# Moving the softmax chain of a graph attention layer by one unit of matrix work

### What does this kernel compute?

```python
def gat_layer(x, W, a_src, a_dst, bias, src, dst, heads, out_c, concat):
    n = x.shape[0]
    h = (x @ W).reshape(n, heads, out_c)
    al_s = jnp.einsum('nhc,hc->nh', h, a_src)
    al_d = jnp.einsum('nhc,hc->nh', h, a_dst)
    e = jax.nn.leaky_relu(al_s[src] + al_d[dst], NEG_SLOPE)
    m = jax.ops.segment_max(e, dst, num_segments=n)
    ex = jnp.exp(e - m[dst])
    z = jax.ops.segment_sum(ex, dst, num_segments=n)
    alpha = ex / (z[dst] + 1e-16)
    out = jax.ops.segment_sum(h[src] * alpha[:, :, None], dst, num_segments=n)
    ...
    return out + bias
...
h = jax.nn.elu(gat_layer(x, W1, a_src1, a_dst1, b1, src, dst, heads=8, out_c=96, concat=True))
out = gat_layer(h, W2, a_src2, a_dst2, b2, src, dst, heads=1, out_c=768, concat=False)
```

### What does the change do?

Everything from `logits` to `columns` moves back by one unit: `logits` of g+2 stands behind unit 2 where it stood behind unit 1, `softmax_max` behind 3 (2), the exponential at 5 (4), `softmax_sum` behind 5 (4), `back` behind 6 (5). The logit columns on VectorE, which stood at the head of the group, stand at unit 2. `columns` stood behind the rows of unit 6 and now stands ahead of those of unit 7, behind that unit's `low`. On ScalarE the four scalings come ahead of the copy of the decay; both stay at 7. No operation is added, dropped or changed in size, and gather and turns stay where they are.

```diff
--- before.py
+++ after.py
@@ -1358,11 +1358,11 @@
                 for u in range(8):
                     if nxt and 1 <= u <= KC:
                         high(g + 1, 1 - w, u - 1)
-                    if chain and u == 4:
+                    if chain and u == 5:
                         exps(g + 2)
                     if chain and u == 7:
+                        weigh(g + 2, w)
                         decay_copy(g + 2, w)
-                        weigh(g + 2, w)
                 if isinstance(g, int) and g == 0:
                     for kk in range(KC):
                         act.activation(s["f1"][:, 0, kk, :].rearrange("p (m h r) -> p m h r", h=EXPERTS, r=HR),
@@ -1471,21 +1471,21 @@
             dve.wait_ge(bias_in, 16)
 
             def body(g, w, nxt, chain):
-                if chain:
-                    logit_columns(g + 2, w)
                 for u in range(8):
+                    if chain and u == 2:
+                        logit_columns(g + 2, w)
                     if nxt and 2 <= u <= KC + 1:
                         low(g + 1, 1 - w, u - 2)
                     if nxt and 1 <= u <= KC:
                         scan_chunk(g + 1, 1 - w, u - 1)
+                    if chain and u == 7:
+                        columns(g + 2, w)
                     unit_rows(g, w, u)
                     if chain:
-                        if u == 2:
+                        if u == 3:
                             softmax_max(g + 2, w)
-                        if u == 4:
+                        if u == 5:
                             softmax_sum(g + 2)
-                        if u == 6:
-                            columns(g + 2, w)
                         if u == 7:
                             reciprocals(g + 2, w)
 
@@ -1547,9 +1547,9 @@
                     unit(g, w, u)
                     if nxt and u < KC:
                         turn(g + 1, 1 - w, u)
-                    if chain and u == 1:
+                    if chain and u == 2:
                         logits(g + 2, w)
-                    if chain and u == 5:
+                    if chain and u == 6:
                         back(g + 2)
 
             groups(pe, body)
```

### Where does the old version spend its time?

One profiled execution on the slowest core, in us unless ns is written; L12 is line 12 of the kernel. 1 busy time (PEld: TensorE's weight loads), 2 busy tenths in 40 slices (PEclk: granted clock), 3 DMA queues, 4 the chain that ended last, 5 costly groups with the idle time before them and its releaser, 6 DMA issues. The chain is left out here.

```text
span 1792.6 us, 25949 instructions
## 1 busy us (share of the span) xinstructions
PE 1594.0 (89%) x8452; PEld 1296.9 (72%) x8452; DVE 1083.9 (60%) x2311; ACT 651.6 (36%) x1116; POOL 700.3 (39%) x807
## 2 busy tenths in 40 slices
PE   8778367999999993799899975999999999999999
PEld 4333246777777783588889974888888888888887
DVE  5573258777777662565575625656656655666663
ACT  4455234544444431233223203323433432342341
POOL 5133368655566203143223004344344334334430
PEclk9889588999999996799999996999999999999999
DMA  9424102322222513123223123453354344335331
GB/s 265 95 82 124 46 11 66 105 72 71 72 71 72 89 42 98 56 80 103 101 79 105 72 88 109 130 182 111 114 166 141 113 142 167 105 124 179 118 106 71
DMA packets 100146, 185.59 MB, mean 104 GB/s; under 512 B 28112, under 2 KB 59138, under 8 KB 99956
## 3 DMA queue, kind: packets, MB, share of 16 engines
q1 hardware_dynamic: 78964, 105.87, 18.1%
q0 software_dynamic: 21120, 78.93, 15.6%
HBM read 121.54 MB, written 63.21 MB: 103 GB/s over the span
## 5 line engine op out<-in xcount | busy, mean ns | idle before, releaser
L1972 PE MATMUL f_p_row<-w1s,f_hs 128*128 128x384 f32 x1440 | 289.0, 340 | 0.0
L1134 PE MATMUL a_p_h<-a_xt,w1s 128*128 128x512 f32 x1080 | 281.2, 411 | 0.0
L1531 PE MATMUL b_p_row<-w2s,b_xt 128*128 128x384 f32 x1440 | 274.5, 347 | 0.0
L1956 PE MATMUL f_p_h<-f_xt,w1s 128*128 128x512 f32 x1080 | 266.6, 398 | 0.0
L1531 PEld LDWEIGHTS b_p_row<-w2s,b_xt 128*128 128x128 f32 x1440 | 258.3, 195 | 6.5 <-issue 6.1
L1972 PEld LDWEIGHTS f_p_row<-w1s,f_hs 128*128 128x128 f32 x1440 | 254.1, 188 | 0.4 <-DVE f_hs L1863 0.3
L1134 PEld LDWEIGHTS a_p_h<-a_xt,w1s 128*128 128x128 f32 x1080 | 204.9, 196 | 43.2 <-issue 2.2
L1956 PEld LDWEIGHTS f_p_h<-f_xt,w1s 128*128 128x128 f32 x1080 | 200.6, 189 | 45.9 <-issue 0.3
L1682 POOL DMA_INDIRECT wraw<-layer,f_stage x80 | 86.3, 1079 | 224.7 <-PE f_p_t L1920 222.1
L1807 DVE TENSOR_TENSOR f_xt<-f_p_t,f_xt 128x384 fp32r<-128x384 f32 x160 | 88.5, 553 | 114.6 <-ACT f_xt L1720 114.3
L1694 POOL TENSOR_TENSOR f_x<-f_x,wraw 128x768 f32<-128x768 f32 x76 | 138.9, 1839 | 23.2 <-DMA f_x<-in_x_dram 22.9
(11 more groups left out here) (304 smaller groups left out, 2616.6 us busy)
## 6 DMA issues: line engine op xcount, KB each, us to landing
f_x<-in_x_dram SPq DMA_DIRECT2D x80, 384.0 KB, 5.4
out_dram<-f_res SPq DMA_DIRECT2D x80, 384.0 KB, 5.8
layer<-b_rows SPq DMA_DIRECT2D x40, 384.0 KB, 2.4
layer<-a_rows SPq DMA_DIRECT2D x50, 256.0 KB, 3.2
layer<-a_rows SPq DMA_DIRECT2D x10, 260.0 KB, 3.1
o_key<-in_dst_dram SPq DMA_DIRECT2D x1, 2500.0 KB, 15.4
o_both<-in_L_gnn_W_dram SPq DMA_DIRECT2D x6, 384.0 KB, 5.6
wraw<-in_L_gnn_W_dram SPq DMA_DIRECT2D x8, 288.0 KB, 28.2
```

Source lines behind the costliest of these rows:

```text
L1134: mm = pe.matmul(out, lhs(x), rhs(y), start=start and i == 0, stop=stop and i == 2, skip_group_check=True)
L1531: mm = pe.matmul(ROW[u % 4][:, 0:HALF], xt[:, w, x, kk, t * P:(t + 1) * P], w2s[:, y, kk, h * HALF:(h + 1) * HALF], start=kk == 0 and i == ...
L1956: mm = pe.matmul(H[(w + m) % 2][:], s["f1"][:, x, kk, m * P:(m + 1) * P], xt[:, w, y, kk, :], start=kk == 0 and i == 0, stop=kk == KC - 1 ...
L1972: mm = pe.matmul(ROW[u % 3][:, 0:HALF], hs[:, x, m, t * P:(t + 1) * P], s["f2"][:, y, m, cols], start=False, stop=m == FC - 1 and i == 2, ...
```

### What were the times without the change?

| | before |
|---|---|
| time, median of three runs | 1795.15 us |
| time of the profiled execution | 1794.35 us |
| its span | 1792.6 us |
| TensorE busy | 1594.0 us (89%) |
| TensorE busy in the second layer, 735 to 1070 us | 305.28 us of 335 us |
| VectorE busy there | 191.67 us |
| ScalarE busy there | 81.95 us |
| mean granted TensorE clock of the span | 0.938 of full speed |

### What did the forecast say?

The prediction took TensorE to bound the kernel, idle in the second layer only at two short waits per group. Its terms, 16 - 2.5 + 2.5 = 16 us saved, gave 1779 us, with a range of 1770 to 1790 us.

### Faster or slower?

Faster: a run takes 1.1% less time than it did.

The kernel after takes 1777.45 us, the median of five runs (1770.16 to 1783.67), against 1795.15 us (1792.92 to 1798.39). The ratio is 0.9893, with a 95% interval of 0.9864 to 0.9923: 19 us faster, between 14 and 24.

A forecast was written before the change was run, and what follows sets the result against it.

The forecast's parts named there:

- TensorE waits because the rows come 18 us after the gather's start, and it is there 2.4 us too early; one unit more (3.7 us) covers it: Second layer, TensorE's wait for the logit columns: nearly all of 18.7 us goes, some 2.5 us stays, removing about 16 us.
- the place of the transposes of the logits: TensorE in the second layer: moved back one unit, the transposes are reached 19.8 us after the gather's start, needing only 18.5.
- the wait ahead of the transposes back stays, at 9 to 10 us: TensorE's second wait, for the scan ending the softmax: 1.2 us a group, 9 to 10 us in 8 groups, against 7.1 before.
- The term for the granted clock: TensorE units running at a lower granted clock after a long wait become fewer, worth 2 to 3 us.
- The sum: Whole forecast saving: 16 us off the first wait, less 2.5, plus 2.5, together 16 us.
- The order on ScalarE: ScalarE's scalings at the group's end: they finish shortly before the next group's first turn.
- The feared way to slower: VectorE's sum 3 us or more late, scalings hold the first turn: 4.5 us lost per group, 1805 us; slower's chance 0.05.

### Why was the prediction right?

**Main cause.** Before, two engines came to the gathered rows too early: VectorE at the head of its group, and TensorE one unit before the rows were there. Moving both by one unit hides most of the gather's latency: TensorE's idle time in the layer fell from 25.9 to 13.0 us. Moving either one alone brings nothing that can be told from none. With only VectorE's logit columns moved, the time was 1.0008 of before (0.9987 to 1.0028); with only TensorE's transposes of the logits moved, 0.9978 (0.9952 to 1.0004); with both, and nothing else, 0.9908 (0.9886 to 0.9930); with the whole change, 0.9893 (0.9864 to 0.9923). The whole change without the move of VectorE's logit columns gave 0.9967 (0.9951 to 0.9984), a third of the gain. With the logits taken from a tile that is there from the start, and the old order kept, it was 0.9832 (0.9810 to 0.9855), with 5.5 us of idle time left, so the latency is what both stood for.

**The step "TensorE waits because the rows come 18 us after the gather's start, and it is there 2.4 us too early; one unit more (3.7 us) covers it": right.** TensorE's wait there fell from 18.7 us in seven groups to 4.1 us in one. 2.5 us had been forecast to remain; the first group kept 4.1 of its 6.1 us.

**The step that credited the gain to the place of the transposes of the logits: incomplete.** The forecast saw that VectorE stands 62.9 us for the rows and holds what follows, but it put no price on that and counted only TensorE's place. With the transposes moved alone, TensorE's wait for the logit columns vanished, and 11.8 us came up ahead of the turns and 9.2 us ahead of the transposes back: VectorE stood 57.9 us for the rows with the scan of the first chunk behind that wait, and the third turn needs this scan. The number came out right because the change moves both.

**The step "the wait ahead of the transposes back stays, at 9 to 10 us": right.** It was 7.1 us before and 8.3 after. The terms of the reason missed both ways and cancelled. From the landed rows to the end of the sum, VectorE was forecast to need some 17.2 us; in the group read after it took 18.1 us (903.64 to 921.78). The rows were forecast to land 1.3 us ahead of TensorE's transposes (19.8 against 18.5 us after the gather's start) and landed 2.9 us ahead (903.64 and 906.53). TensorE's own way from there to the transposes back, forecast at 14.6 us, took 14.5. With only the logit columns and the transposes of the logits moved and the rest of the chain left in place, this wait was 4.0 us, and the ratio 0.9908. So the moves of maximum, exponential, sum, transposes back and columns were not needed; these runs show no gain from them.

**The term for the granted clock, 2 to 3 us: too small for the profiled execution, and no fixed number.** Busy time in the layer fell by 6.1 us for the same matmuls (305.0 to 298.8), at a mean granted clock of 0.98 instead of 0.96. With the two moves alone it fell by 2.0 us, at 0.97. A run of the kernel after with ScalarE's two steps in the old order had 2 us less idle time and 10.9 us more busy time, at 0.94. The five runs of the kernel after spread over 13.5 us (1770.16 to 1783.67), and their mean granted clock goes the same way, from 0.944 in the fastest to 0.936 in the slowest.

**The sum.** Idle time of TensorE in the layer was forecast to fall by 18.7 + 7.1 - 2.5 - 9.6 = 13.7 us and fell by 12.9. With the clock that makes 16 us forecast, 19.1 in the layer by the profile, and 17.7 us between the medians. The 5.8 us that the profiled execution gained ahead of the layer's units come from instructions that the change does not touch. The forecast of 1779 us lies 1.6 us from the median, where single runs of the kernel after differ by up to 13.5 us; that closeness is luck, the idle time is not.

**The order on ScalarE** was forecast as enough, with the four scalings done shortly before the first turn. In the profile after they ended at 897.56 and the turn began at 898.72. With the old order put back no turn waited for them either, and the ratio was 0.9915 (0.9889 to 0.9941), which cannot be told from the whole change.

The feared way to slower, a sum 3 us late and turns held by the scalings, did not come: the longest wait ahead of the transposes back was 2.0 us.

### What carries over to other kernels?

When a transfer's latency is uncovered, list every engine that comes to its result, and what stands behind that wait on each: moving one consumer leaves the wait with the other or hands it on. Here neither of two moves alone gave a gain that could be told from none, and the pair gave 19 us (1792.02 to 1773.20). Place a wait where the engine would get there anyway, behind work that others need, rather than at the head of a loop body. And before comparing kernels by one profile, split the stage into idle and busy time: the idle part is the schedule, the busy part of an equal set of matmuls is the granted clock of that run.

### What did the runs show of the hardware?

**The same short gap leaves the clock up in one group and lowers it in another.** TensorE idled 0.9 us, ran eight one-column transposes and two matmuls on one partition, and then 36 full matmuls took 6.53 us in one group of the profile after and 8.10 us in one of the run with ScalarE's order put back. The granted clock over the two stretches was 1.00 and 0.81, so in the second it was partly at the lower of its two levels, 1.2 and 2.4 GHz. Within the second run, seven groups were slowed behind gaps of 0.88 to 0.91 us and one, behind 0.92 us, was not. The Trainium skill, "TensorE: Matmul & The Clock Gate", section "What's actually happening", says that "the default state is throttled, and activity releases the throttle"; the traces agree in so far as time was lost behind these gaps, and they show that the gap's length alone does not decide it. That page also calls the window of the monitor that sets this clock free-running, which would fit; no run here tests it.

**A small GpSimd copy is stretched by VectorE.** The copy of 128x8 integers that starts each gather takes 0.19 us in seven of the layer's eight groups of the profile after, and between 0.77 and 1.76 us in seven groups of the one before. In one group of the run with the transposes of the logits alone moved it took 1.85 us, beside these:

```profile
862.48 1.27 DVE L1406 TENSOR_TENSOR_SCAN b_run_sum<-b_expo,b_run_sum 1x512 f32<-1x512 f32 x1
862.54 1.85 POOL L1272 COPY b_stage<-pos 128x8 int32 x1 [20.02 <-PE b_p_t L1518]
863.68 0.65 DVE L1435 TENSOR_TENSOR b_xt<-b_agg,b_xt 128x512 fp32r<-128x512 f32 x1
```

It starts just after the scan's start and ends at 864.39, right behind the end of the subtraction (864.33). Both neighbours read two tiles in SBUF. In the profile after, the copy runs inside a scan of a chunk, one of whose two tiles (`b_p_t`) lies in PSUM, and is not stretched:

```profile
886.49 1.27 DVE L1430 TENSOR_TENSOR_SCAN b_agg<-b_decay,b_agg,b_p_t 128x512 f32<-128x512 f32 x1
...
887.13 0.19 POOL L1272 COPY b_stage<-pos 128x8 int32 x1 [19.41 <-PE b_p_t L1518]
```

The Trainium skill, "SBUF — State Buffer", section "SBUF: two separate sides", says that VectorE and GpSimd share one port pair under an exclusive lock for a whole instruction, also where a VectorE instruction with two inputs from SBUF meets a GpSimd instruction that reads SBUF. The traces agree.

So the later sum has a side effect: it no longer meets the copy. Between a group of the kernel before with a copy of 1.37 us and one of the kernel after with 0.19 us, the first transfer of the gather is issued 1.2 us sooner after the copy's start, a part of the 1.6 us by which the rows came sooner (18.1 and 16.5 us). The gain does not rest on it: with only the logit columns and the transposes of the logits moved, the copy still took 0.74 to 1.57 us in six groups, and the ratio was 0.9908.
